# Letting the weight-preparation stream run past layer 0 during the first feed-forward stage

## What was changed

The limit on the stream is None from the start, so steps of layer 1 are emitted as soon as those of layer 0 are used up. That happens in the second token tile of the first feed-forward stage; the 384 steps of layer 1 and their casts are then emitted through the second, third and fourth tile of that stage, and none is left for the retention stage. The set of steps and their order are unchanged.

```diff
         r["_pp_step"] = lambda: pp.step(1)
-        lim_l0 = next(i for i, st in enumerate(pp.steps) if st[0].startswith("L1"))
-        pp.limit = lim_l0
+        pp.limit = None
```

## The computation

```python
def ffn(x, w1, w2, h1, h2, w3, scales):   # ternary weights (out, in), one scale per output
    h = silu(lin(x, w1) * s1) * (lin(x, w2) * s2)      # 1024 -> 4096
    h = gelu(lin(h, h1) * sh1)                         # 4096 -> 4096
    h = gelu(lin(h, h2) * sh2)                         # 4096 -> 4096
    return lin(h, w3) * s3                             # 4096 -> 1024

# layer 0: attention = retention with decay mask, 4 heads (q, k of 256, v of 512), gate, Wo
# layer 1: attention = softmax over a window of 64 keys, 16 heads of 64
for layer in (0, 1):
    x = x + 0.5 * ffn(layernorm(x), *W[layer].ffn)
    x = x + attn[layer](layernorm(x), *W[layer].attn)
    x = x + 0.5 * ffn(layernorm(x), *W[layer].ffn)
```

## Where the time went without the edit

| what | value |
|---|---|
| time, median of 2 runs | 22316.08 us (22298.41 to 22333.76) |
| profiled execution | 22198.52 us, span 22196.9 us on its slowest core |
| spans of the eight cores | 21451.5 to 22196.9 us |
| PE busy | 13260.7 us (60%) |
| ACT busy / DVE busy / POOL busy | 5082.5 / 2513.6 / 454.7 us |
| chain that ended last | PE 53%, ACT 18%, DMA 10%, DVE 9%, another core or an unknown queue 4%, issue 3%, SPq 2% |
| DMA queues, share of 16 engines | q1 19.3%, q10 12.2%, q0 (software) 10.7% |

### Profiler output for the unedited kernel

How to read it: one execution, slowest core, us unless ns; L and a number is a source line. 1 busy time by engine, 2 the same in 40 slices (tenths; PEclk the granted TensorE clock), 3 DMA queues, 4 the chain that set the end, 5 groups by cost and what they waited for, 6 DMA issues and landing times.

```text
span 22196.9 us, 145353 instructions; the slowest of 8 cores (21451.5 to 22196.9 us)
## 1 busy us (share of the span) xinstructions
PE 13260.7 (60%) x52369; PEld 5543.5 (25%) x53356; DVE 2513.6 (11%) x4893; ACT 5082.5 (23%) x5688; POOL 454.7 (2%) x839
## 2 busy tenths in 40 slices
PE   1014557768414458677686867777533336776867
PEld 0001223323101223233232323323211112332323
DVE  0000010010313320100001010000133331001010
ACT  0001122221302221222212122221344442222221
POOL 0011000000001100000000000000000000000000
PEclk8557778888656668888887777777655557788887
DMA  8968963334697544333342333333100002333333
GB/s 116 116 149 178 184 114 104 103 91 113 110 139 153 132 97 108 91 104 100 89 109 78 104 89 95 90 92 98 56 4 4 4 2 78 98 102 90 118 92 105
DMA packets 1783114, 2163.75 MB, mean 97 GB/s; under 512 B 976636, under 2 KB 996248, under 8 KB 1775512
## 3 DMA queue, kind: packets, MB, share of 16 engines
q1 hardware_dynamic: 1299752, 988.14, 19.3%
q10 hardware_dynamic: 411776, 746.77, 12.2%
q0 software_dynamic: 70896, 419.48, 10.7%
HBM read 1935.76 MB, written 427.82 MB: 106 GB/s over the span
## 4 chain that ended last, share of the span: by engine, by line
PE 53%; ACT 18%; DMA 10%; DVE 9%; another core or an unknown queue 4%; issue 3%; SPq 2%; DVEq 0%; ACTq 0%; POOLq 0%; POOL 0%
PE psb L504 46%; ACT L587 3%; ACT L572 3%; SPq L245 2%; DMA B_bf<-s_L_ffn_h_w 2%; ACT L535 2%; DMA ppw<-s_L_ffn_h_w 2%; DVE B_bf L550 2%; DMA s_L_ffn_h_w<-ppw 1%; ACT L1497 1%; ACT A_bf L587 1%; ACT A_bf L572 1%; DMA B_bf<-s_L_ffn_w_w 1%; ACT L349 1%
## 5 line engine op out<-in xcount | busy, mean ns | idle before, releaser
L504 PE MATMUL psb<-A_bf,B_bf 128*128 128x512 bf16 x36123 | 9009.3, 410 | 2720.2 <-ACT A_bf L587 853.5
L504 PEld LDWEIGHTS psb<-A_bf,B_bf 128*128 128x128 bf16 x36864 | 3793.2, 103 | 7936.3 <-issue 5207.8
L504 PE MATMUL psb<-B_bf 128*128 128x512 bf16 x8026 | 2215.4, 434 | 2331.7 <-DMA B_bf<-s_L_ffn_w_w 1766.7
L504 PEld LDWEIGHTS psb<-B_bf 128*128 128x128 bf16 x8192 | 878.8, 108 | 3685.2 <-issue 3079.5
L572 ACT ACT_TABLE_LOAD x512 | 656.9, 1283 | 4737.9 <-PE psb L504 4729.9
L587 ACT ACT_TABLE_LOAD x512 | 656.9, 1283 | 4226.7 <-PE psb L504 4218.7
L535 ACT ACT_TABLE_LOAD x512 | 656.9, 1283 | 3347.7 <-PE psb L504 3339.7
L600 DVE TENSOR_SCALAR B_f<-psb,L_ffn_w_s_fm 128x512 f32<-128x512 f32 x128 | 95.5, 746 | 11566.1 <-PE psb L504 11566.1
L1519 PE MATMUL psb<-id,B_f 128*128 128x128 f32 x736 | 216.8, 430 | 1106.8 <-DVE B_f L1509 1106.8
L550 DVE TENSOR_SCALAR B_bf<-psb,L_ffn_w_s_fm 128x512 bf16<-128x512 f32 x512 | 381.7, 745 | 3876.8 <-PE psb L504 3876.8
L349 ACT ACT_TABLE_LOAD x192 | 246.3, 1283 | 1489.0 <-DVE x_res L604 966.2
(11 more groups left out here) (145 smaller groups left out, 5871.8 us busy)
## 6 DMA issues: line engine op xcount, KB each, us to landing
B_bf<-s_L_ffn_h_w ACTq DMA_DIRECT2D x2048, 256.0 KB, 3.4
B_bf<-s_L_ffn_h_w SPq DMA_DIRECT2D x2048, 256.0 KB, 3.4
B_bf<-s_L_ffn_w_w SPq DMA_DIRECT2D x768, 256.0 KB, 3.2
B_bf<-s_L_ffn_w_w ACTq DMA_DIRECT2D x768, 256.0 KB, 3.3
s_L_ffn_h_w<-L_ffn_h_w POOLq DMA_DIRECT2D x16, 8192.0 KB, 212.5
s_L_ffn_h_w<-ppw POOLq DMA_DIRECT2D x512, 256.0 KB, 4.7
s_L_ffn_w_w<-L_ffn_w_w POOLq DMA_DIRECT2D x6, 8192.0 KB, 79.8
s_L_ffn_w_w<-ppw POOLq DMA_DIRECT2D x192, 256.0 KB, 4.7
```

The source lines that it names most:

```text
L504: cx.inc(cx.pe, t.matmul(banks[oj][:, 0:ncol], wring[slot][:, oj * 128:(oj + 1) * 128], rhs, start=(ic == 0), stop=(ic == n_ic - 1)))
```

## On the chip

The kernel now needs 2.7% more time.

The changed kernel takes 22941.76 us (median of 11 runs, 22706.26 to 23303.34), the kernel before 22309.91 us (10 runs, 21923.52 to 22781.28). The ratio is 1.0272 with a 95% interval of 1.0195 to 1.035: slower by 2.7%, with an interval that begins just under 2%. The shortest executions on record, 21923.52 and 22233.58 us, are 310 us apart.

The account below looks back on a forecast made before the run. With the work unchanged, the prediction took what counts to be which stage stands still for the moved steps and casts. Its terms, -510 + 460 + 90 + 230 = +270 us, gave about 22590 us, range 22250 to 22950 us.

Parts of the forecast that it names:

- Direction: Whole kernel: the work stays the same but moves from retention to feed-forward; +270 us, slightly slower, within 2% (chance 0.67).
- Retention, -510 us: In retention, TensorE's 483.9 us stall for the second head's loads and some 30 us of smaller waits go.
- The casts, +460 and +90 us: First feed-forward stage, tiles two to four: SyncE's queue blocks behind casts, delaying slices; +460 us large, +90 us smaller casts.
- The steps, +230 us: Same feed-forward tiles: 384 steps' DMA traffic adds 0.35 us each, some 130 us; waiting for three buffers may add 100.
- The other side: Feed-forward tiles' idle DMA (share near 0.36) takes casts and steps with little stall: about 22000 us; chance 0.06 (over 2% faster).

## Looking back

### Why the change made the kernel slower, and where the prediction was off

The main cause: the preparation of layer 1's weights (casts to bf16, and 384 steps of a transposing load and a store) was moved from a stage that leaves the DMA engines idle to one that lives on them, and there its transfers hold up the weight slices, the 256 KB pieces that each serve eight matmuls. Retention by itself uses 0.04 of the DMA; a tile of the feed-forward uses 0.37, and its matmuls wait for their slices. While a large cast runs beside such a tile the engines are 0.98 to 1.01 busy, the slices get a tenth of the bytes, and 34 to 42 matmuls run in 100 us instead of some 300. The second to fourth tile of the first feed-forward stage, into which the work was moved, became 1106 us longer (2773 to 3879 us), retention 451 us shorter (2301 to 1850 us on core 2). The difference of 655 us is close to the 632 us between the medians of the whole times (22309.91 to 22941.76 us); between the shortest executions it is 310 us. Whole times also carry the stages behind, which the change leaves alone; behind the first tile after retention they took 12701 to 13214 us on the cores of the profile of before. The two parts add up: with the steps alone in those tiles and no large casts they took 3173 us (+400), with the casts alone and the steps left in retention 3463 us (+690), together +1090 of the +1106. That holds for the medians; on the cores 2 and 3 the parts make 923 of 1155 us and 940 of 1171 us, and what the rest is there stays open.

The prediction was 22590 us, slower but most likely within 2%, made of four terms: -510 us for retention, +460 for the two large casts, +90 for the small ones, +230 for the steps' traffic. The measured median lies inside its range of 22250 to 22950 us by 8 us, which is luck: the change was put at +270 us and came to +632, and the 2.7% measured is not the "within 2%" that had the best chance (0.67), though the interval begins just under 2%. All three sizes were off the same way: 59 us too much gain in retention, 140 us too little cost for the casts and 170 for the steps, 369 us together.

- Direction: right. It said that the work stays the same, and that it would cost more in the feed-forward than it gave back in retention.
- Retention, -510 us: -451 us. The stall there, TensorE's wait for loads of the second head, did vanish. The term took its length, 483.9 us, from core 6 (459.1 us on core 2), and the 30 us of smaller waits that were to go with it stayed: 50.9 us of waits for such loads before, beside the stall, and 60.9 us after.
- The casts, +460 and +90 us: +690 us measured by themselves. The step that failed here is the reason given, that SyncE's queue would stand behind the casts and hold the slices. The casts cost their 690 us with no step of layer 1 in those tiles; and with the slices of the changed kernel moved to ScalarE's queue, where no step is, the three tiles took 3943 us, no less than the 3879 us of the change. What holds the slices is the DMA engines: beside a cast their share was 0.98 to 1.01, and in 100 us the cast's queue and the two slice queues passed 368, 368 and 365 packets. The cast's packets hold 30.9 KB and those of the slices 1.8 KB, so the slices got a tenth of the bytes. The wait in SyncE's queue that the prediction read in the chain of before was real, but it stood beside casts that filled the same engines, and a wait of one queue doesn't tell the two causes apart.
- The steps, +230 us: +400 us. The 3.0 us of DMA for a step was near (1.9 for the load and at most 0.97 for the store), and so was the share that was to be reached (0.84 in a tile full of steps, where 0.86 was taken). The mis-sized term is what a step adds to the pace: 0.98 us in that tile, not 0.35 us, with another 100 us at most for buffers. It was a difference of two near numbers, 5.75 us with a step and 5.4 us without, and small errors on both sides made it: beside steps the slices' own DMA time rose from 1.9 to 2.3 us for a pair of slices, and a tile without steps takes 5.2 us for a pair. The large matrices, which are most of a tile, ran with the engines above 0.9 busy most of the time, and slices took 6 us to land where they took 3.5. Taking the slices out of SyncE's queue left the tiles at 3181 us, and in the run with steps and no large casts TensorE's waits for slices rose by 153 us on the queue without steps and by 127 us on the one with them, so neither order nor the three buffers explains it.
- The other side, that the idle DMA of the tiles takes up casts and steps with little stall: refuted. Idle on average was not idle when needed. Where a thing was nearly free, it was the steps in retention: 1859 us with all 384 of them and no casts, 1849 us with none.

Open: why a packet of a cast takes 4.0 us, whether by the DMA engine itself or by the DRAM behind it, which eight cores use at once; no run tried one core alone. What the place of the slices behind the steps costs by itself is not measured: the run that took them away from it also left them one turn in place of two at the engines. With casts only, the cores 2 and 3 lost less (3320 and 3334 us) than the other six (3431 to 3533 us), which also isn't explained. Cutting the casts in pieces brought 109 us; what that came from was argued and not tested.

### What to carry to other kernels

Before work is moved into a stage with an idle share on some unit, ask whether that stage waits for the same unit, and look at the share inside its main loop, not at its average. A background copy is nearly free beside compute that has its operands, as the 384 steps were in retention; beside a stream of weights with three slices of lookahead the same steps cost 400 us, and the casts 690 us. Look at the packet sizes of the queues that meet, too: one that moves large packets takes most of the engines' time. And a queue that stands in the chain of waits is not yet the cause: move the waiting work to another queue and see if the time goes with it, and what else the move changes.

### What was not expected of the hardware

A cast in pieces of 8 MB did not share the DMA engines evenly with plain loads: queue by queue the packets came out even (368, 368, 365), but with 30.9 KB against 1.8 KB in a packet the slices were left 13.3 of 127 GB/s, and single slices landed after up to 87.0 us instead of 3.5. With all slices on one queue their packets were 338 beside 339 of the cast, and their part fell to 5.9 of 113 GB/s. A transposing load of 256 KB took 1.9 us of all 16 engines, about twice its plain store of the same bytes (at most 0.97 us).
